# Layer 1 of image 1 added to the output by an accumulating DMA, a third tap product on ScalarE in the late strips, and another layout of the last strip

**Trace summary.** How to read it: one execution, slowest core, us unless ns; L and a number is a source line. 1 busy time by engine, 2 the same in 40 slices (tenths; PEclk the granted TensorE clock), 3 DMA queues, 4 the chain that set the end, 5 groups by cost and what they waited for, 6 DMA issues and landing times.

```text
span 546.6 us, 7132 instructions; the slowest of 8 cores (543.5 to 546.6 us)
## 1 busy us (share of the span) xinstructions
PE 471.2 (86%) x2289; PEld 238.2 (44%) x2289; DVE 490.9 (90%) x590; ACT 392.6 (72%) x713; POOL 334.3 (61%) x232
## 2 busy tenths in 40 slices
PE   1119889999999999999998999999999999989795
PEld 0016555655555543444433444444444444433342
DVE  2779789999999999999999999999999999997375
ACT  1315598888888988878888777777777777736464
POOL 0602247777777777788877557777776777546200
PEclk9999899999999999999999999999999999999799
DMA  7993033232325611111111113333333333011387
GB/s 209 329 335 139 1 97 97 59 97 60 96 59 149 198 20 20 21 20 19 19 22 21 19 20 81 87 90 93 94 92 91 92 95 95 38 40 66 126 299 278
DMA packets 16821, 53.06 MB, mean 97 GB/s; under 512 B 2064, under 2 KB 2064, under 8 KB 16784
## 3 DMA queue, kind: packets, MB, share of 16 engines
q1 hardware_dynamic: 12384, 44.96, 24.8%
q0 software_dynamic: 4032, 7.34, 9.3%
q10 hardware_dynamic: 368, 0.30, 0.2%
HBM read 43.16 MB, written 16.78 MB: 110 GB/s over the span
## 4 chain that ended last, share of the span: by engine, by line
DVE 39%; issue 22%; PE 18%; ACT 14%; DMA 4%; SPq 2%; POOL 0%; DVEq 0%; ACTq 0%; POOLq 0%
DVE psY L1086 24%; DVE psS L1101 11%; PE psA L802 4%; DMA X<-in_x_dram 4%; PE psOL L858 4%; ACT xh L458 3%; ACT wm L515 2%; SPq L358 2%; PE psY L1001 2%; PE psOL L1001 2%; PE psB L1001 2%; ACT wm L508 1%; ACT ob L539 1%; ACT junk L548 1%; DVE w2p L1142 1%
## 5 line engine op out<-in xcount | busy, mean ns | idle before, releaser
L1086 DVE SCALAR_TENSOR_TENSOR psY<-xh,vectors,psY 128x1024 f32<-128x1024 f32 x184 | 236.1, 1283 | 1.1
L1101 DVE SCALAR_TENSOR_TENSOR psS<-side,vectors,psS 128x512 f32<-128x512 f32 (+1 forms) x256 | 184.3, 720 | 2.7 <-ACT psS L495 0.2
L1308 POOL TENSOR_TENSOR X<-X,ob 128x512 f32<-128x512 f32 x62 | 82.0, 1323 | 119.6 <-ACT ob L539 119.5
L858 PE MATMUL psOL<-wm,packed 128*128 128x512 f32 x252 | 121.2, 604 | 3.1 <-issue 3.0
L1329 POOL TENSOR_TENSOR zl<-zl 128x1024 f32<-128x1024 f32 x40 | 94.8, 2369 | 6.0 <-ACT zl L484 4.1
L802 PE MATMUL psA<-hi,w2p 128*128 128x512 f16 (+5 forms) x324 | 94.1, 358 | 0.0
L802 PE MATMUL psA<-hi,wa 128*128 128x304 f16 (+9 forms) x312 | 86.0, 316 | 0.0
L484 ACT ACTIVATE zl<-xh,vectors 128x1024 f32<-128x1024 f32 x64 | 69.9, 1141 | 8.7 <-DVE psY L1086 8.1
L1303 POOL TENSOR_TENSOR lo<-X,hi 128x1024 f16<-128x1024 f32 x32 | 68.1, 2131 | 3.1 <-ACT hi L575 3.1
L858 PEld LDWEIGHTS psOL<-wm,packed 128*128 128x128 f32 x252 | 46.4, 191 | 46.7 <-issue 41.6
L539 ACT ACTIVATE ob<-psOL,vectors 128x512 f32<-128x512 f32 x62 | 42.7, 688 | 22.0 <-PE psOL L858 21.8
(11 more groups left out here) (212 smaller groups left out, 750.9 us busy)
## 6 DMA issues: line engine op xcount, KB each, us to landing
X<-in_x_dram SPq DMA_DIRECT2D x48, 512.0 KB, 5.6
out_dram<-X SPq DMA_DIRECT2D x31, 512.0 KB, 3.2
hi<-in_x_dram POOLq DMA_DIRECT2D x28, 256.0 KB, 4.5
X<-in_w_t_dram SPq DMA_DIRECT2D x2, 640.0 KB, 20.8
X<-in_w_t_dram SPq DMA_DIRECT2D x2, 512.0 KB, 19.3
packed<-in_weights_dram SPq DMA_DIRECT2D x1, 640.0 KB, 20.2
out_dram<-X SPq DMA_DIRECT2D x2, 256.0 KB, 3.4
wm<-in_dft_dram ACTq DMA_DIRECT2D x1, 256.0 KB, 6.1
```

What stands on the lines that cost most here:

```text
L858: last = mm(out_bank(n, t), woutt[:, h, :], wm[:, n % 2, h, t * TP:(t + 1) * TP], start=(h == 0), stop=(h == 1))
L1086: V.scalar_tensor_tensor(out=rows_of(tap_y), in0=xh[:, 8 * j + dy:8 * j + dy + 8, dx:dx + W], scalar=kk[i % 2][:, TAPS + k:TAPS + k + 1], ...
L1101: V.scalar_tensor_tensor(out=side_y(n), in0=side[:, 8 * j + dy:8 * j + dy + 8, dx:dx + side_width(n)], scalar=kk[i % 2][:, k:k + 1], in1=s ...
L1308: P.tensor_tensor(half(n, t), half(n, t), ob[:, t, :], ALU.add).then_inc(x1_ready, 1)
```

**Old kernel.**

| what | value |
|---|---|
| time, three runs | 548.23 us (547.42 to 549.0) |
| the profiled execution: time, span | 548.62 us, 546.6 us |
| busy, share of the span | VectorE 90%, TensorE 86%, ScalarE 72%, GpSimd 61% |
| `tap` (L1086), 128x1024 | 184 with mean 1283 ns, and 32 first ones with mean 1314 ns |
| `side_tap` (L1101) | 256, mean 720 ns |
| tap product by ScalarE (L484) | 64, mean 1141 ns |
| sum of tap products by GpSimd (L1329) | 40, mean 2369 ns |
| residual add by GpSimd (L1308) | 62, mean 1323 ns |
| store of a strip, 512 KB | 31, 3.2 us to landing |
| load of a strip, 512 KB | 48, 5.6 us to landing |

**Task.**

```python
def L0(x):                                   # x: (16, 128, 128, 128), x here is groupnorm(x)
    xh = conv1x1(x, w_in, b_in)              # 128 -> 256 channels
    pooled = mean(xh, axis=(2, 3))
    kernels = (relu(pooled @ kg_w1.T + kg_b1) @ kg_w2.T + kg_b2)   # 3x3 taps of each image and channel
    y = depthwise_conv3x3(xh, kernels)
    y = y * tanh(softplus(y))                # mish
    return conv1x1(y, w_out, b_out)          # 256 -> 128 channels
def L1(x):                                   # groupnorm(x) again
    xf = fftshift(fft(x, axis=1)) * freq_mask
    xc = complex(amp_w @ xf.real + amp_b, phase_w @ xf.imag + phase_b)
    return relu(real(ifft(ifftshift(xc))))   # all of it is one 128x128 matrix over the channels, and a bias
x = x + L0(groupnorm(x))
return x + L1(groupnorm(x))
```

**Patch.**

- Layer 1 of the first image: ScalarE writes the relu over the strip itself in SBUF. The strip without layer 1 (x1) has been stored to the output by then, three slots after its own; GpSimd issues a DMA with `accum_op=ALU.add`, which adds the relu to the output in HBM. Loads into the ring wait for this DMA.
- `summed(n)` is 3 for the slots from 19 on too: one tap fewer on VectorE, one product more on ScalarE, one sum more on GpSimd.
- Strip 31 has a side of 48 columns and 80 columns of convolution, which then take two banks and two matmuls for each product. In slot 31 the output products of strip 30 and layer 1 go ahead of the last convolution taps, and the mish of the convolution goes behind that of the taps.
- Of the six left products two stand ahead of the output product of strip 31, two behind it, and two behind the group sums of the statistics; four of their relus stand behind the statistics.

```diff
--- before
+++ after
@@ -27,6 +27,7 @@
 WIDE = 10
 NARROW = 52
+LAST = 48
 STATS = (B - 1) * STRIPS
...
@@ -35,11 +36,11 @@
 
 def summed(n):
-    return 1 if n == 0 else 3 if STATS_END <= n < LAG1 else 2
+    return 1 if n == 0 else 3 if n >= STATS_END else 2
 
 
 def side_width(n):
-    return NARROW if n < WIDE else SIDE
+    return NARROW if n < WIDE else LAST if n == N - 1 else SIDE
 
...
@@ -183,7 +184,7 @@
         layer1_mm = sem("layer1_mm")
         relu_done = sem("relu_done")
-        added = sem("added")
+        z_added = [sem(f"z_added{j}") for j in range(4)]
         bn_done = sem("bn_done")
...
@@ -249,7 +250,8 @@
 
             cw = W - side_width(n)
-            parts = ((psA, 0, ROWS // 2), (psL, ROWS // 2, ROWS)) if n < WIDE else ((psA, 0, ROWS),)
+            second = psL if n < WIDE else psB[:, 0, :]
+            parts = ((psA, 0, ROWS),) if side_width(n) == SIDE else ((psA, 0, ROWS // 2), (second, ROWS // 2, ROWS))
             return [(ps[:, 0:(r1 - r0) * cw].rearrange("p (r c) -> p r c", c=cw), r0, r1) for ps, r0, r1 in parts]
...
@@ -330,7 +325,7 @@
                 if n >= X_SLOTS:
                     m = n - X_SLOTS
-                    eng.wait_ge(stored[m % 4], 16 * (m // 4 + 1))
+                    eng.wait_ge(z_added[m % 4], 16 * (m // 4 + 1))
                 else:
...
@@ -351,7 +346,9 @@
             def store(m):
                 b, s = m // STRIPS, m % STRIPS
-                eng.wait_ge(added, 2 * m + 2)
+                eng.wait_ge(x1_ready, 2 * m + 2)
+                if m >= 4:
+                    eng.wait_ge(stored[m % 4], 16 * (m // 4))
                 eng.dma_start(out[b, :, s * SP:(s + 1) * SP], strip(m)).then_inc(stored[m % 4], 16)
...
@@ -363,13 +360,11 @@
 
             for n in range(N):
-                if n >= LAG1 + 1:
-                    store(n - LAG1 - 1)
+                if 3 <= n < STRIPS + 3:
+                    store(n - 3)
                 if STRIPS <= n + 3 < N:
                     load_x(n + 3)
 
-            for m in range(N - LAG1 - 1, N - STRIPS):
-                store(m)
             for s in range(STRIPS):
...
@@ -377,6 +372,7 @@
             for j in range(4):
                 eng.wait_ge(stored[j], 16 * (N // 4 + (j == (N - 1) % 4)))
+                eng.wait_ge(z_added[j], 16 * (N - STRIPS) // 4)
                 eng.wait_ge(x_in[j], 16 * (N - STRIPS) // 4)
...
@@ -552,9 +548,10 @@
                     eng.wait_ge(layer1_bias_ready, i + 1)
                 eng.wait_ge(layer1_mm, 2 * m + t + 1)
-                if m >= 1:
-                    eng.wait_ge(added, 2 * m + t - 1)
-                act(relu_z(t), psL, ACT.Relu, bias=lb[:, i % 2:i % 2 + 1]).then_inc(relu_done, 1)
+                if t == 0:
+                    eng.wait_ge(stored[m % 4], 16 * (m // 4 + 1))
+                    eng.wait_ge(x1_squared, m + 1)
+                act(half(m, t), psL, ACT.Relu, bias=lb[:, i % 2:i % 2 + 1]).then_inc(relu_done, 1)
 
...
@@ -656,7 +653,8 @@
                 if s == 1 and b >= 1:
                     moments("1", b - 1)
-                mish_conv(n)
+                if n < N - 1:
+                    mish_conv(n)
                 if m == 0:
...
@@ -679,6 +677,8 @@
                         evacuate_side(n + 2, t)
                 mish_taps(n)
+                if n == N - 1:
+                    mish_conv(n)
                 if n == 0:
...
@@ -692,7 +692,9 @@
                 m, t = LEFT[q]
                 eng.wait_ge(layer1_mm, 2 * m + t + 1)
-                act(left_z(q), left_bank(q), ACT.Relu, bias=lb[:, 0:1]).then_inc(relu_done, 1)
+                if t == 0:
+                    eng.wait_ge(stored[m % 4], 16 * (m // 4 + 1))
+                act(half(m, t), left_bank(q), ACT.Relu, bias=lb[:, 0:1]).then_inc(relu_done, 1)
 
...
@@ -703,17 +705,17 @@
             eng.wait_ge(tapped, tapped_before(N - 1) + 1)
             eng.wait_ge(base_summed, N - 1)
-            for q in range(4):
+            for q in range(2):
                 left_relu(q)
             mish_side(last)
-            left_relu(4)
             squares_1(N - 2)
             eng.wait_ge(x1_squared, last)
             for t in range(2):
                 last_squares(t)
             moments("1", B - 1)
             stats_group("1", B - 1, small_last)
-            left_relu(len(LEFT) - 1)
+            for q in range(2, len(LEFT)):
+                left_relu(q)
             layer1_bias(B - 1, small_last)
...
@@ -934,6 +936,8 @@
                 if n >= 1:
                     eng.wait_ge(mish_conv_done, n)
+                if n == N - 1:
+                    eng.wait_ge(hidden_ready, 4 * N)
                 eng.wait_ge(lo_ready, min(n + 2, N))
...
@@ -945,6 +949,13 @@
                 if m == 0:
                     layer1_mean(0, small_slot)
+                if n == N - 1:
+                    conv(n, slice(5, TAPS - 1))
+                    product_out(n - 1, 0)
+                    layer1(m, 1)
+                    conv(n, slice(TAPS - 1, TAPS))
+                    product_out(n - 1, 1)
+                    return
                 conv(n, slice(5, TAPS))
...
@@ -977,12 +988,15 @@
             eng.wait_ge(hidden_ready, 4 * N)
             eng.wait_ge(mish_conv_done, N)
-            for q in range(5):
+            for q in range(2):
                 left(q)
             for t in range(2):
                 product_out(N - 1, t)
+            for q in range(2, 4):
+                left(q)
             group_moments("1", B - 1, small_last)
-            left(5)
+            for q in range(4, 6):
+                left(q)
             eng.wait_ge(x1_ready, 2 * (N - 1))
...
@@ -1329,9 +1343,14 @@
                                     ALU.add).then_inc(base_summed if last else part_summed, 1)
 
-            def add(m, t, z):
-                eng.wait_ge(relu_done, 2 * m + t + 1)
-                P.tensor_tensor(half(m, t), half(m, t), z, ALU.add).then_inc(added, 1)
+            def add_z(m):
+
+                b, s = m // STRIPS, m % STRIPS
+                eng.wait_ge(relu_done, 2 * m + 2)
+                if m >= 4:
+                    eng.wait_ge(z_added[m % 4], 16 * (m // 4))
+                eng.dma_start(out[b, :, s * SP:(s + 1) * SP], strip(m),
+                              accum_op=ALU.add).then_inc(z_added[m % 4], 16)
 
...
@@ -1355,8 +1374,7 @@
                     cast(n + 2)
                 if m >= 1:
-                    for t in range(2):
-                        add(m - 1, t, relu_z(t))
+                    add_z(m - 1)
                 if 1 <= n < N - 3:
...
@@ -1384,13 +1402,10 @@
 
             residual(N - 2, 1)
-            for t in range(2):
-                add(N - LAG1 - 1, t, relu_z(t))
-            for q, (m, t) in enumerate(LEFT):
-                if q == 5:
+            for m in range(N - LAG1 - 1, N - STRIPS):
+                if m == N - STRIPS - 2:
                     root("1", B - 1)
-                    eng.wait_ge(layer1_folded, B)
-                add(m, t, left_z(q))
+                add_z(m)
 
```

More of the change, by code:

```diff
@@ L292, in taps_f32 @@
             return (taps0 if i == 0 else (wtmp[:], zt[:, 0:3 * C], w1f[:, 0:3 * C]))[u]
-        def relu_z(t):
-            return (zt[:], w1f)[t]
         def xh_bank(n, u):
@@ L312, in left_bank @@
             return (psB[:, 0, :], psB[:, 1, :], psY[:, 0, :], psY[:, 1, :], psL, psB[:, 0, :])[q]
-        def left_z(q):
-            return zl[:, q, :]
         def final_pair(s):
```

**Outcome.** The kernel now needs 1.6% less time.

The kernel after takes 539.02 us (538.9 to 540.38, four runs) beside 547.83 us (546.8 to 549.0) of the kernel before: a ratio of 0.9844, with a 95% interval of 0.9818 to 0.9871, or 8.8 us less. The prediction said 540.3 us and a range of 536.5 to 545.5.

What follows compares the result with a forecast made beforehand. VectorE, almost never idle in the late slots with TensorE close behind, was taken as the limit. Gains of 2.5 us in the slots and 5.5 us at the end sum to 8 us, giving 540.3 us, between 536.5 and 545.5.

Steps and rivals of the forecast that it cites:

- TensorE becomes the limit of the slots: Slots 19 to 30: one tap less on VectorE leaves TensorE the limit at about 13.2 us, gaining about 2.5 us.
- VectorE's lag comes due in slot 31: Slot 31: TensorE's 2.57 us wait for strip 30's side taps and slow products behind it, about 4 us to gain.
- Two of six left products remain ahead of the output product of strip 31.: Slot 31: left products cost 3.44 us and more there; two of six remain, four fall into gaps of the statistics.
- The last stage stays as it is.: Last stage, at the kernel's end: its 28.6 us unchanged.
- The 80 columns cost TensorE about 1.5 us, and take as much from VectorE.: Strip 31: 80 columns of convolution add about 1.5 us of TensorE and take as much from VectorE.
- ScalarE and GpSimd have room, and the accumulating DMA arrives in time.: Late slots: ScalarE at 14.59, GpSimd at 16.06 of 20 us; the DMA has over a slot before its load.
- The strongest way to the other side: Ring loads and final stores: accumulating DMAs hold loads up by 1 us a slot, giving 556 us; chance of slower 0.07.

**Why the prediction was right, and which of its steps were not.**

**The main cause.** The kernel went from 547.83 to 539.02 us mainly because VectorE no longer arrives late at the output product of strip 31, the last one. Counted from the first edge product in the convolution of strip 31, VectorE's side taps of that strip ended after 18.8 us in the original and after 14.0 us in the changed kernel, and the stretch from that edge product to the last stage fell from 28.51 to 23.68 us. With the third tap product taken back out of the changed kernel, and nothing else, the kernel took 547.57 us beside 549.09 us for the original: most of the gain is gone, and 4.5 us of it are found in this stretch, on the mean of the cores (28.17 us without the product). With the third product alone put into the original kernel, it took 544.84 us, 4.2 us less. The second part of the gain is the last stage, 2.26 us shorter because TensorE's clock no longer falls ahead of it.

**"TensorE becomes the limit of the slots, 0.1 to 0.3 us each, about 2.5 us in all."** The limit was named rightly, the size was wrong. A full slot took 14.02 us before, with VectorE never waiting, and 13.96 us after, with VectorE waiting about 0.9 us in each: 0.06 us a slot, and 0.35 us in all (157.47 to 157.12 us). The prediction had 13.5 us for a slot and 13.2 us for TensorE's part. It divided the length of a window by the taps counted in it, 62 in 120 us. From mark to mark a slot is 14.02 us, so 120 us hold about 60 taps at seven a slot; two more in the count, where the window cuts strips at its ends, make a slot half a microsecond too short.

**"VectorE's lag comes due in slot 31", with about 4 us from TensorE's wait there and the slow products behind it, and 5.5 us in all with the left work moved away.** The place was right and the total nearly so: strip 31 to the last stage takes 4.83 us less. The terms were not. The wait of 2.57 us went, but the slow products (3.18 us for four on the slowest core) came on five of eight cores only, and the other three, which ran them at full clock behind the same wait, took only 0.1 to 0.6 us less for the stretch. What counts is when VectorE ends the side taps of strip 31. The third product brings that end 3.5 us forward (18.8 to 15.3 us, put in alone), the 48 columns 1.3 us (15.3 to 14.0 us). Nor is it a debt that grows in the slots: from strip 20 to strip 30 VectorE's distance to TensorE is the same within 0.25 us. It comes up in slots 30 and 31, which have no input products and take TensorE less, 11.6 us for slot 30, while VectorE still had 14.01 us of taps. By the trace, 2.1 of the 3.5 us are the two taps saved in strips 30 and 31, at 1.05 us each; 0.6 us is that VectorE, no longer the limit, starts strip 30 earlier; and 0.8 us is the first tap of strip 31, recorded at 2.08 us before and at 1.29 us with three products. The taps saved in the slots ahead of those became waiting time. That the third product in slots 30 and 31 alone would bring nearly the whole was not tried.

**Two of six left products remain ahead of the output product of strip 31.** Right, and worth 1.6 us in this stretch: with the left products back in their old places the changed kernel took 544.58 us (the original 549.09 beside it), because five products and their relus keep TensorE and ScalarE from the output product, while VectorE is done.

**"The last stage stays as it is."** This step failed, and by luck it offset the first (2.26 us not counted on, where the slots brought 0.35 us and not 2.5). The stage took 27.93 us after and 30.19 us before, 2.26 us less, on all eight cores. (The prediction's 28.6 us ends one group of products earlier; the same core took 30.28 us to the last one.) Its work is the same; what changed is the clock it starts at: 0.51 before (the lower level, 1.2 GHz), after TensorE had worked 1.77 of 5 us in the statistics, and 1.00 after, when four left products (layer 1 products of the first image, which don't need the statistics) fill that gap. It is shown by putting the left products back (30.35 us for the stage, granted clock 0.52 again, with VectorE's lag gone all the same) and by moving them alone in the original kernel (27.93 us). The original's trace shows the low clock there, 0.76 from 510 to 520 us, and the prediction took it for fixed.

**"The 80 columns cost TensorE about 1.5 us, and take as much from VectorE."** Taken as even, they are a gain, because VectorE's side taps are what the output product of strip 31 waits for. With the side at 64 columns the kernel took 542.62 us, about 2 us more by the ratios: 1.3 us of wider side taps on every core, and on five of eight cores another 1.6 us, where a wait of 2.40 us brought the clock down for the output products.

**"ScalarE and GpSimd have room, and the accumulating DMA arrives in time."** Both right: TensorE's busy share in the slots did not move. But the DMA was not needed either. With GpSimd's adds kept and all else changed the kernel took 540.16 us, with 157.14 us from slot 19 to the edge product of strip 31, 23.59 us from there to the last stage and 27.93 us for it, the same as with the DMA to 0.1 us. GpSimd carries the third sum beside the adds at 18.37 us busy of 20. The strongest way to the other side, slow accumulating DMAs, did not come: they land 6.2 us after their issue, where a plain store of the same 512 KB takes 4.8 us in the same kernel.

**The parts are not additive.** Undone one at a time from the changed kernel, the third product costs 6.7 us, the places of the left products 3.9 us and the 48 columns 2.2 us (the ratios 0.9966, 0.9915 and 0.9884 less 0.9844, times 549.09 us; each is uncertain by 1.7 us): 12.8 us for a gain of 8.8. The same three stretches say so too, 11.3 us one by one for 7.4 us together. Each is worth most when the others have cleared the way. With the left products in their old places, the kernel with the third product alone (544.84 us) and the one with the third product, the 48 columns, the new order of slot 31 and the DMA (544.58 us) are equal. The left products moved alone save the last stage 2.3 us and lose 1.7 us ahead of it, since TensorE, still waiting for VectorE, then waits with nothing to do and loses its clock there. What the new order of slot 31 brings by itself was not tried.

**What to carry to other kernels.**

Where two engines are nearly even in the slots of a skewed pipeline, relieving one of them gains little there; look at the last slots, where the other engine runs out of work first, and at the first product that needs the lagging engine's last result. Measure a slot between two like marks that are whole slots apart, not by counting records in a window. Where TensorE must wait in a serial chain of small steps, move independent products into that gap: here four of them were worth 2.3 us in the stage behind it, through the clock alone. But see what wait they filled where they stood: moved alone, they left one of 2.8 to 3.65 us and cost 1.7 us there. Before replacing adds by an accumulating DMA, try the rest of the change without it.

**What the runs showed of the hardware.**

- The same wait of TensorE brought the granted clock down on some cores and not on others, in one execution of one program. In the original kernel a wait of 2.57 us was followed by products at the lower level on five of eight cores (3.18 us for four of them on core 0, 1.96 us on core 3); with 64 columns in strip 31 one of 2.40 us on five of eight (2.71 us instead of 1.95); and with the left products moved alone waits of 2.89 and 3.65 us on seven, while the eighth, with 2.82 us, kept its clock. A single wait of 1.22 us was followed by no fall on any of eight cores (changed kernel); with waits of 1.79, 2.00 and 1.21 us within 13 us, it fell on one of eight (two tap products). Such cores differ by 1.6 us or more in one stretch while they agree to 0.02 us when the clock stays up (23.67 to 23.69 us in the kernel after).
- With the accumulating DMAs GpSimd's sums of tap products took 2502 ns, with its own adds 2365 ns (between 330 and 450 us); its DMA issues took 867 ns for an accumulating store. What slows the sums was not tried. The Trainium skill, page "DMA: Bandwidth & Descriptors", section "SWDGE vs HWDGE vs iDMA", says that an accumulate during a DMA can only be issued by GpSimd. The trace agrees in that all of it is in the software queue, which moved 7.34 MB before and 15.73 MB after.
